# Weight products that alternate between TensorE's row halves, and output products gathered into one bank

## The edit

The queries of both heads of a pair now follow each other (row half 0, row half 1), into the same two banks as before. All 16 output products go into one bank, in an order in which the row half changes at every product and the column group of 32 is another each time in a run of four; one copy of 128x512 takes them out in place of four copies of 32x512. All of them stand ahead of the norm. The transposed prototypes, which stood ahead of the projections, follow them.

```diff
-    BANK = (7, 0, 2, 5, 6, 1, 7, 6, 2, 1)
+    BANK = (7, 0, 2, 5, 6, 1, 6, 2, 1)
...
-        def copy_outputs(n, s):
-            for j in (s, s + 2):
-                rows = slice(j * LD, (j + 1) * LD)
-                last = nc.scalar.copy(m.Wvo0[rows, :, :], self.bank(n)[rows, :].rearrange("p (g o) -> p g o", o=D))
-            last.then_inc(self.copied, 1)
+        def copy_outputs(n):
+            nc.scalar.copy(m.Wvo0[:, :, :], self.bank(n).rearrange("p (g o) -> p g o", o=D)).then_inc(self.copied, 1)
...
-        def queries(n, s):
-            k, bank = slice(s * HD, (s + 1) * HD), self.bank(n)
+        def queries(n):
             for c in range(NC):
-                last = nc.tensor.matmul(bank[:, c * LD:(c + 1) * LD], self.T0q[k, c, :], self.T0k[k, c, :], start=True, stop=True)
-            last.then_inc(self.made, 1)
-
-        def outputs(n, s):
-            k, bank = slice(s * HD, (s + 1) * HD), self.bank(n)
-            for c in range(NC):
-                j, g = (2 * c + s) % HG, (2 * c + s) // HG
-                last = nc.tensor.matmul(bank[j * LD:(j + 1) * LD, g * D:(g + 1) * D], self.T0v[k, c, :],
-                                        self.wo0[k, c, :], start=True, stop=True)
+                for s in range(2):
+                    k, bank = slice(s * HD, (s + 1) * HD), self.bank(n + s)
+                    last = nc.tensor.matmul(bank[:, c * LD:(c + 1) * LD], self.T0q[k, c, :], self.T0k[k, c, :], start=True, stop=True)
+                    if c == NC - 1:
+                        last.then_inc(self.made, 1)
+
+        def outputs(n):
+            for c in range(0, NC, 2):
+                for h in (2 * c, 2 * c + 3, 2 * c + 2, 2 * c + 1):
+                    s, j, g = h % 2, h % HG, h // HG
+                    k = slice(s * HD, (s + 1) * HD)
+                    last = nc.tensor.matmul(self.bank(n)[j * LD:(j + 1) * LD, g * D:(g + 1) * D], self.T0v[k, h // 2, :],
+                                            self.wo0[k, h // 2, :], start=True, stop=True)
             last.then_inc(self.made, 1)
...
         turn_norm(0)
         group, before = m.prepare.tensor_groups(pe), m.prepare.BEFORE
         group(before)
-        group(before + 1)
         pe.wait_ge(*m.queries_ready)
         pe.wait_ge(*m.down_loaded)
         for job in self.jobs[1:4]:
             project([job])
+        group(before + 1)
         group(before + 2)
-        group(before + 3)
```

More of the change, by code:

```diff
@@ L1016, in __init__ @@
                                  (m.AT[:, :, :], [self.An[:, c * P:(c + 1) * P] for c in range(NR // P)], all_proto)]
-        self.groups = len(self.transposes) + 4 + len(self.proto_transposes)
+        self.groups = len(self.transposes) + 3 + len(self.proto_transposes)
         m.first_loaded = (self.first_loaded, 16 * len(self.first_loads))
@@ L1119, in group @@
                 copy_queries(n, n - 3)
-            elif n < 7:
-                copy_outputs(n, n - 5)
+            elif n == 5:
+                copy_outputs(n)
             else:
-                copy_transposes(n, self.proto_transposes[n - 7])
+                copy_transposes(n, self.proto_transposes[n - 6])
         return group
@@ L1170, in group @@
                 pe.wait_ge(moe.parts.sem, moe.parts.at(0, 3))
+                pe.wait_ge(moe.mix.sem, moe.biased(0))
                 pe.wait_ge(self.copied, 3)
[L1172 to L1175, removed]
+                queries(n)
             elif n == 5:
@@ L1178, in group @@
                 pe.wait_ge(self.o_loaded, 16)
[L1179 to L1184, removed]
+                outputs(n)
+            elif n > 5:
+                pe.wait_ge(self.copied, (5, 3, 6)[n - 6])
+                transpose(n, self.proto_transposes[n - 6])
         return group
@@ L2544, in program @@
             m.side_free_for_fold = (weights.copied.sem, weights.copied.at(0))
-            m.side_free_for_moe = {1: (prepare.copied, 8), 2: (fold.copied.sem, 5)}
+            m.side_free_for_moe = {1: (prepare.copied, 7), 2: (fold.copied.sem, 5)}
             m.m1_ready = (fold.m1_in.sem, 16)
```

## What the kernel has to compute

```python
x = x + 0.5 * _L0_ffn_ref(_layernorm(x), ...)          # mixture of experts
x = x + _L0_attn_ref(_layernorm(x), Wq, Wkv_down, Wk_up, Wv_up, Wout)   # latent attention
x = x + 0.5 * _L0_ffn_ref(...)
x = x + 0.5 * _L1_ffn_ref(...)                         # prototypes
x = x + _L1_attn_ref(...)                              # local attention
x = x + 0.5 * _L1_ffn_ref(...)

def _L0_attn_ref(x_bld, Wq, Wkv_down, Wk_up, Wv_up, Wout):   # 16 heads of 64, latent of 32
    q_blhd = jnp.einsum('bld,dhk->blhk', x_bld, Wq)
    latent_bll = jnp.einsum('bld,dc->blc', x_bld, Wkv_down)
    k_blhd = jnp.einsum('blc,chk->blhk', latent_bll, Wk_up)
    v_blhd = jnp.einsum('blc,chk->blhk', latent_bll, Wv_up)
    attn = jnp.einsum('bqhd,bkhd->bhqk', q_blhd, k_blhd) / jnp.sqrt(jnp.asarray(HD, dtype=x_bld.dtype))
    ...
    y_blhd = jnp.einsum('bhqk,bkhd->bqhd', attn, v_blhd)
    return jnp.einsum('bqhd,hdo->bqo', y_blhd, Wout)
```

## The kernel as it stood

| what | value |
|---|---|
| time before, median of 3 runs | 443.88 us (431.04 to 447.24) |
| time of the profiled execution | 435.87 us |
| span of the profiled execution, core 6 | 434.3 us (cores 427.8 to 434.3) |
| granted TensorE clock, core 6 | 0.913 of full |
| PE busy | 375.3 us, 86% |
| ACT busy | 244.6 us, 56% |
| DVE busy | 225.6 us, 52% |
| POOL busy | 161.0 us, 37% |

### Profiler output for the unedited kernel

One profiled execution on the slowest core, in us unless ns is written; L12 is line 12 of the kernel. 1 busy time (PEld: TensorE's weight loads), 2 busy tenths in 40 slices (PEclk: granted clock), 3 DMA queues, 4 the chain that ended last, 5 costly groups with the idle time before them and its releaser, 6 DMA issues. The chain is left out here.

```text
span 434.3 us, 11333 instructions; the slowest of 8 cores (427.8 to 434.3 us)
## 1 busy us (share of the span) xinstructions
PE 375.3 (86%) x3612; PEld 279.0 (64%) x3612; DVE 225.6 (52%) x703; ACT 244.6 (56%) x880; POOL 161.0 (37%) x226
## 2 busy tenths in 40 slices
PE   5997899889879988999687497969879999989887
PEld 4485666578556766756564375548468878877566
DVE  2545375654753675556773575465243344355454
ACT  1435678868767777577731125645235655766322
POOL 5540157865444576168550200443021211332110
PEclk9866579999999997799899869986988999999999
DMA  6840312121642541210000000000000000000001
GB/s 175 162 149 24 78 46 57 44 74 27 156 135 51 191 115 39 66 32 3 0 2 2 0 0 2 3 2 2 0 2 2 4 2 2 5 2 2 3 19 31
DMA packets 21321, 18.54 MB, mean 43 GB/s; under 512 B 7824, under 2 KB 16336, under 8 KB 21008
## 3 DMA queue, kind: packets, MB, share of 16 engines
q1 hardware_dynamic: 18384, 13.63, 12.5%
q10 hardware_dynamic: 2880, 4.19, 3.4%
HBM read 7.32 MB, written 2.62 MB: 23 GB/s over the span
## 5 line engine op out<-in xcount | busy, mean ns | idle before, releaser
L1737 POOL TENSOR_TENSOR latent_p<-latent_p,latent_rinv 128x512 f32<-128x512 f32 (+1 forms) x96 | 83.6, 899 | 82.7 <-DVE latent_rinv L1598 82.7
L1679 ACT ACTIVATE latent_p<-bank,latent_nmax 128x128 f32<-128x128 f32 (+3 forms) x128 | 67.4, 539 | 16.4 <-DVE latent_nmax L1593 15.9
L1593 DVE TENSOR_REDUCE latent_nmax<-bank 128x1 f32<-128x384 f32 (+3 forms) x88 | 54.5, 636 | 23.3 <-PE bank L1826 23.1
L1824 PE MATMUL bank<-latent_stack,q_stack 128*128 128x128 f32 (+3 forms) x128 | 53.3, 468 | 12.9 <-ACT latent_p L1679 10.2
L2075 POOL TENSOR_TENSOR local_p<-local_p,local_rinv 128x256 f32<-128x256 f32 x32 | 19.8, 619 | 85.0 <-DVE local_rinv L2127 84.2
L1836 PE MATMUL bank<-ident,latent_p 128*128 128x128 f32 x320 | 46.3, 289 | 4.9 <-POOL latent_p L1737 3.0
L2262 ACT ACTIVATE local_p<-bank,local_nmax 128x65 f32<-128x65 f32 x128 | 38.6, 325 | 11.9 <-DVE local_nmax L2122 11.9
L1687 ACT COPY latent_pT<-bank 128x512 f32<-128x512 f32 x56 | 32.4, 592 | 21.6 <-PE bank L1836 21.0
L1836 PEld LDWEIGHTS bank<-ident,latent_p 128*128 128x128 f32 x320 | 37.7, 150 | 7.8 <-issue 7.5
L1824 PEld LDWEIGHTS bank<-latent_stack,q_stack 128*128 128x128 f32 x128 | 27.2, 215 | 22.9 <-issue 22.6
L402 PE MATMUL bank<-expert_w,moe_xnT 128*128 128x512 f32 x64 | 34.7, 648 | 2.0 <-ACT moe_wT L360 1.1
(11 more groups left out here) (288 smaller groups left out, 747.1 us busy)
## 6 DMA issues: line engine op xcount, KB each, us to landing
q_stack<-q_high SPq DMA_DIRECT2D x56, 64.0 KB, 2.0
q_stack<-q_low SPq DMA_DIRECT2D x56, 64.0 KB, 2.0
Wqk<-in_L_attn_w_qkv SPq DMA_DIRECT2D x2, 512.0 KB
products_per_g<-fold_buf ACTq DMA_DIRECT2D x1, 1024.0 KB, 6.4
rows_per_h<-products_per_g ACTq DMA_DIRECT2D x1, 1024.0 KB, 7.0
products_per_h<-fold_buf ACTq DMA_DIRECT2D x1, 1024.0 KB, 4.6
x_res<-in_L_attn_x_bld SPq DMA_DIRECT2D x2, 256.0 KB, 3.9
expert_w<-in_L_ffn_expert_w SPq DMA_DIRECT2D x1, 512.0 KB, 7.7
```

Source lines behind the costliest of these rows:

```text
L1593: nc.vector.tensor_reduce(self.nmax[:, u % 2, j0:j1], self.scored(u, beat), AX.X, ALU.max, negate=True).then_inc(self.mx.sem, 1)
L1679: nc.scalar.activation(self.p[:, u % self.PBUFS, j, 0:n], self.scored(u, beat)[:, j - j0, :], ACT.Exp, bias=self.nmax[:, u % 2, j:j + 1], ...
L1737: last = nc.gpsimd.tensor_tensor(pu, pu, bc(self.rinv[:, u % 4, j:j + 2], 2, end - start), ALU.mult)
L1824: nc.tensor.matmul(bank[:, j - j0, :], self.qS[:, (b * NG + g) % 2, j, qb * P:(qb + 1) * P], self.latS[:, b, 0:(qb + 1) * P], start=True, ...
```

## Timing with the edit

The edit saved 0.72% of the run time.

The changed kernel is a little faster: the ratio of its time to that of the kernel before is 0.9928, with a 95% interval of 0.9907 to 0.9949, about 3.1 us; each kernel ran 20 times. Its median is 430.06 us (428.68 to 433.55); the kernel before, run beside it, has a median of 434.36 us. The ratio leaves out the slow runs, in which the cores of a die have a lower clock, and two of the three runs behind the 443.88 us were of that kind.

The account below looks back on a forecast made before the run. The prediction took TensorE as the bound from 24 us, at half clock. Queries (likeliest 1.5 us saved) and outputs (about 2.5) bring the first projection 3.3 us earlier, 3 reaching the end; it predicted 439 us, range 427 to 447.

Parts of the forecast that it names:

- the last one, from the sum to the time: Whole kernel: predicted 439 us, because the spread of the runs before (431 to 447) outweighs the 3 us.
- The prediction's own sum: Queries to first projection: projection 3.3 us earlier, of which 3 us were expected to reach the end.
- Within 2%: Whole kernel: time within 2% of the kernel before, chance 0.86; faster by over 2% had 0.10.
- The place: From 24 us, TensorE is the bound; the norm's transpose and then the first projection wait for it.
- the size on the path: First projection: starts near 31.1 us instead of 34.42, 3.3 us earlier.
- a floor set by the norm's input: Ahead of the norm's transpose: its input is there at 28.8 us, so no more can be had.
- The queries: Query products, 5.59 us on TensorE: two can run beside each other, saving nothing to 2.5 us, likeliest 1.5.
- queries that gain nothing: Case where alternating the queries saves no time: the first projection still starts about 1.8 us earlier.
- The outputs: All 32 output records: 1 to 1.5 us instead of 3.84, about 2.5 us saved, scaled from the local scores.
- ScalarE's saved copies: Output copies: two saved on ScalarE, where it has slack; no separate time gain was given.
- The slower case: Score units: clock at half speed some 15 us more, costing about 8 us net, giving 449 us; chance 0.04.

## Looking back

### Why the prediction was right in its sum and wrong in its time

The main cause of the measured outcome is the shorter TensorE queue ahead of the first latent projection. The time from the first query product (`Wqk0`) to the first projection fell from 9.80 to 6.94 us, by 2.86 (means of the cores), and the kernel gained 0.72% of 434 us, 3.1 us. When eight extra copies on ScalarE put 2.5 us of idle time back in that place and nothing else was undone, the gain was gone (ratio 1.0007, 0.9979 to 1.0035). The distance to the first projection is not the whole account: two other kernels had it at the same 8.15 us, one with nothing but the queries alternated and one with all outputs moved behind the norm's transpose, and they took 0.997 and 0.9939 of the time before. The second had the higher clock in the projections and scores behind it; what gave it that clock is not shown.

- **The predicted time, 439 us, failed.** The step that failed is the last one, from the sum to the time. The prediction's own sum was 3 us to the end, and 3.1 us came. But it put the kernel at 439 us, "as the spread of the runs before (431 to 447) outweighs the 3 us". That is 4.9 us under the median of the three runs, 443.88, and the middle of their spread; no term of the sum leads to it. With 20 runs the median before is 434.36 us, so 439 forecast a slower kernel where a faster one came. The profiled execution had taken 435.87 us, and the lowest run 431.04; 435.87 less 3 is 433, and the kernel took 430.06. The range of 427 to 447 held the time, near its lower end. Within 2% was right, but the text let the spread drown a gain of 0.7% that is clear once both kernels are run beside each other.
- **The place was right, and the size on the path too, in part by luck.** TensorE's queue was said to hold back the norm's transpose and the first projection, with a floor set by the norm's input. The transpose now starts 5.02 to 5.06 us after the first query on all cores and waits for VectorE. The projection was forecast 3.3 us earlier, from the rows of core 6; on that core it came 3.56 us earlier (10.49 to 6.93), in the mean of the cores 2.86. Two terms erred against each other: on core 6 the queries took 3.17 us where about 4.0 were forecast, and the outputs 1.93 where about 1.2 were, so that both were done 5.0 us after the first query, near the forecast 5.2.
- **The queries were undersized.** Forecast was "between nothing and 2.5 us saved, likeliest 1.5" of 5.59 us. They take 2.32 us on the mean of the cores against 4.89, so 2.6 us are saved; on core 6, which the forecast was read from, 2.4. At half clock one starts per 107 ns in place of 213. With the alternating queries alone the kernel gained 0.3% (0.997, 0.9944 to 0.9995), and with them alone undone the gain was no longer measurable (0.9987); the projection then came 1.4 us earlier than before, where 1.8 had been forecast for queries that gain nothing. Neither half makes the whole: the outputs' share is that none of them stands between norm and projection.
- **The outputs were sized too low and credited wrongly.** Forecast was 1 to 1.5 us for all 16 outputs (`Wvo0`); they take 1.9. From 64 records of 64 columns in 0.9 us at full clock, the local scores that the forecast was scaled from, the right scaling is 14 ns, times two for the clock, times two for 128 columns: 56 ns, 1.8 us for 32. The second doubling was not carried through. And "about 2.5 us saved" was given to the alternation: with the outputs back in half-by-half order, but in their new place, they take 2.76 us, and the kernel is as fast as the whole change (0.9927). What counts on the path is their place ahead of the norm and the freed time there, since they then hide almost wholly behind VectorE's statistics: the norm's transpose starts at 5.21 us in the mean and not at 5.04. How much of the time that place is worth stays open: with all outputs moved behind the norm's transpose the kernel took 0.9939 of the time before, and the interval (0.9912 to 0.9966) holds the whole gain.
- **ScalarE's saved copies were said to have slack, and had.** The prediction counted two; the change saves three, one copy for four. The kernel with all three saved and only the queries undone shows no gain that can be measured (0.9987, 0.9961 to 1.0012). No run changes the copies alone, so a share of some tenths of a us is not excluded.
- **The slower case, a clock that stays low, came in part, and its price did not.** The prediction gave it 0.04 and a price of about 8 us against the gain's 3, from some 15 us more at half speed. After the change the clock rose only 18 to 20 us after the first query on five of the eight cores, where it had risen at 11 to 15 us on seven of them before: some 6 us later. The first scores still came 2.85 us earlier (14.82 after 17.67 us) and the second score unit 3.2. What a higher clock there would give is seen with the outputs kept behind the norm's transpose: on one core the 8 us from 33 us on had a granted clock of 0.84 and not 0.50, and of the 1.2 us by which the first projection was later 0.8 had come back by the second score unit (means of the cores).

### What to carry to other kernels

Find the engine that sets the floor before sizing a speed-up: here the queue ahead of the norm's transpose could shrink by about 1.6 us before VectorE took over, and the other 1.2 us on the way to the projection came from the work taken out from between the two. Alternate row halves where each product fills all columns of its half; where the products already change column group, check whether the work is hidden first. Take the predicted time from the run that the profile comes from, less the sum, and treat the spread of the runs before as a width, not as a shift.

### What the runs showed of the hardware that was not expected

TensorE can start a product beside earlier ones of the other row half: with the 16 outputs in half-by-half order (first all of row half 0, then all of row half 1) in one block, there were four starts per 213 ns in the middle of the block against two at its ends, on all eight cores, and the block took 2.76 us where two separate blocks took 3.84. The Trainium skill, "TensorE: Matmul & The Clock Gate", section "The mechanism", says that matmuls start and end strictly in program order; in this trace their starts do not, as that order would need the first half's 16 records to start in pairs before the second half's first, and only eight do; the measurement decides.

Delay on the path had a price that depended on its kind: 1.9 us more before the first projection with TensorE busy cost 0.9 us at the first scores, while 2.5 us with TensorE idle cost 2.4 us there. The granted clock from 33 to 41 us was 0.87 in the first (core 2) and 0.66 in the second (core 0). A busy TensorE did not always do this: with the queries alone alternating it also ran on to the first projection without a gap, and that projection took 2.07 to 2.08 us, its length at half clock, on every core.
